# A recurrent cell between two expert layers: the states' products with the queries on TensorE, in batches of four steps

### What does this kernel compute?

```python
# x: (2, 1024, 128), all float32
def cell(x, W_in, W_k, W_v, W_q, W_beta, b_beta, W_out):          # H = 8 heads, N = 32
    xp = silu(x @ W_in.T)
    k, v, q = proj(W_k), proj(W_v), proj(W_q)                     # (t, b, 8, 32) each
    beta = sigmoid(proj(W_beta) + b_beta)
    S = zeros(b, h, n, n)
    for t in range(1024):
        kn = k[t] / (norm(k[t]) + 1e-6)
        delta = v[t] - einsum('bhij,bhj->bhi', S, kn)
        S = tanh(beta[t][..., None] * S + delta[..., None] * kn[..., None, :])
        Sq = einsum('bhij,bhj->bhi', S, q[t])
        out[t] = Sq * silu(Sq)
    return out.reshape(b, t, 256) @ W_out.T

def ffn(x):                                                       # 64 experts of width 64, the best 8 per token
    aff = x @ centroids.T
    chosen = top8(aff + biases)
    w = sigmoid(aff[chosen]); w = w / (sum(w) + 1e-8)
    routed = sum over chosen e of w[e] * (silu(x @ W_up[e]) @ W_down[e])
    return silu(x @ Ws_up) @ Ws_down + routed

x = x + 0.5 * ffn(layernorm(x))
x = x + cell(layernorm(x))
x = x + 0.5 * ffn(layernorm(x))
return x
```

### What was edited?

The query product on VectorE, its loads of broadcast queries (QB) from memory and the row sums on TensorE go. Instead, after each four steps TensorE transposes the four new states (`turn`), VectorE copies the transposes from PSUM to ST in two instructions of 256 columns (`turned_copy`), and TensorE multiplies each with 16 columns of queries, laid out as blocks with zeros between them (`ask`). VectorE takes the 32-row blocks that matter from PSUM, four times per half tile (`take`), and builds the blocks of queries once per tile (`cell_inputs`, n of 10 to 13). The states and keys now lie interleaved, two groups by turns. VectorE's `outer` of the second half stands ahead of the odd slot's work. TensorE's work is ordered by slots. The FFN sums of both FFNs share one PSUM bank, and several slot numbers move.

```diff
-CELL_OUT_ACT, CELL_OUT_DVE = 28, (31, 40)
+CELL_OUT_ACT, CELL_OUT_DVE, CELL_OUT_PE = 15, (17, 21), 18
+BATCH = 4
+NBATCH = STEPS // BATCH
+PER_HALF = NBATCH // 2
+TURN_AT, COPY_AT, ASK_AT, TAKE_AT = 1, (5, 7), 7, (10, 11, 12, 13)
...
-INPUTS_DVE = (0, 1, 2, 3, 12, 14, 15, 16, 18)
-INPUTS_ACT = (4, 6, 11, 12, 13, 15, 16)
+INPUTS_DVE = (0, 1, 2, 3, 12, 14, 15, 16, 18, 19, 20, 21, 23)
+INPUTS_ACT = (4, 6, 11, 13, 15, 16)
+INPUTS_PE = (3, 5, 7)
...
+        ST = sb("ST", [P, 2, BATCH, P])
+        SR = sb("SR", [P, RING, WS])
...
-                    for done, count, rows_dram, width, src, stored in (
...
+                    sp.wait_ge(pd, k * PD + 8)
+                    for b in range(B):
+                        sp.dma_start(key_rows[:, :, 66 * b:66 * b + 66].rearrange("s t w -> t s w"),
+                                     KT[b * STEPS:(b + 1) * STEPS, :, 2 * b:2 * b + 66]).then_inc(k_stored, 16)
+                    sp.wait_ge(k_stored, 32 * (k + 1))
                     for r in range(NGRP):
                         if there(k - 1):
 
-                            sp.wait_ge(pq_done, (k - 1) * STEPS + GRP * (r + 1))
...
+                            sp.wait_ge(outer_done, (k - 1) * 2 * STEPS + 2 * GRP * (r + 1))
+                        for s in range(4):
+                            steps = slice(GRP * r, GRP * r + GRP)
+                            sp.dma_start(KB[N * s:N * s + N, steps, :].rearrange("p t w -> p (t w)"),
+                                         key_rows[s, steps].rearrange("t w -> (t w)").partition_broadcast(N)).then_inc(kb_in[r], 16)
...
-            def row_sums(j, first, steps, part=0, parts=1):
...
-                    ins = pe.matmul(cell_ps[:, G * first:G * (first + steps)],
-                                    IDENT[:], PQ[:, first // HALF, c, first % HALF:first % HALF + steps, :],
...
+            def turn(j, b):
+
+                if j > 0 or b > 0:
+                    pe.wait_ge(turned_copied, 2 * (j * NBATCH + b))
+                pe.wait_ge(s_done, j * 2 * STEPS + 2 * BATCH * (b + 1) + 2)
+                for i in range(BATCH):
+                    ins = pe.transpose(turned_ps[:, P * i:P * i + P], SR[:, (b * BATCH + i) % RING, 2:130], IDENT[:])
+                ins.then_inc(turned, 1)
+
+            def ask(j, b):
+
+                if b == 0:
+                    pe.wait_ge(pd, (j + 1) * PD)
+                if b % PER_HALF == 0 and j + b > 0:
+                    pe.wait_ge(sq_taken, 4 * (2 * j + b // PER_HALF))
+                pe.wait_ge(turned_copied, 2 * (j * NBATCH + b + 1))
+                for i in range(BATCH):
+                    t = b * BATCH + i
+                    ins = pe.matmul(asked_ps[:, 16 * (t % HALF):16 * (t % HALF) + 16], ST[:, b % 2, i, :],
+                                    QBLK[:, j % 2, t, :, :], start=True, stop=True)
+                ins.then_inc(asked, 1)
...
+            def background(k, slot):
+                if ffns(k):
+                    for number, first, span, sums_at in passes(k):
+                        if slot == first:
+                            start_pass(number)
+                        for e in range(CH):
+                            if slot == chunk_slot(first, span, e):
+                                chunk(number, e)
+                for j, batches, at in ((k - 2, range(NBATCH - 1, NBATCH), 0), (k - 1, range(NBATCH - 1), 2 * BATCH)):
+                    for b in batches:
+                        if there(j) and slot == at + 2 * BATCH * b * (at > 0) + TURN_AT:
+                            turn(j, b)
+                        if there(j) and slot == at + 2 * BATCH * b * (at > 0) + ASK_AT:
+                            ask(j, b)
+                if there(k - 2) and slot == CELL_OUT_PE:
+                    cell_output(k - 2)
+                for n in range(GT):
+                    if there(k - 2) and slot == route_slots(k)[2][n]:
+                        gate_step(1, k - 2, n + 1)
+                    if there(k) and there(k + 1) and slot == ROUTE_PE[0][n]:
+                        gate_step(0, k + 1, n + 1)
+                for n in range(PT):
+                    if there(k) and slot == INPUTS_AT + INPUTS_PE[n]:
+                        cell_inputs(k, n + 1)
 
             def iteration(k):
-                last = isinstance(k, int) and k == LAST_CELL
...
+                for slot in range(2 * STEPS):
+                    background(k, slot)
...
-                        act.wait_ge(q_stored, 64 * k)
-                    act.copy(QT[:], kq_ps[:, M:2 * M]).then_inc(pa, 1)
...
-                g = 2 * h + hh
-                ins = act.activation(QS[:, g, :], SR[:, (t - 1) % RING, g, 0:N], ACT.Identity,
+                ins = act.activation(QS[:, h, :, hh], half_of(SR, (t - 1) % RING, h).rearrange("p (j g) -> p g j", g=2)[:, hh, :], ACT.Identity,
...
+                elif n >= 10:
+                    g = n - 10
+                    b, rows = g // 2, slice(STEPS * (g // 2), STEPS * (g // 2) + STEPS)
+                    if n == 10 and k == 0:
+                        dve.wait_ge(pool_consts, 3)
+                        dve.wait_ge(q_cleared, 1)
+                        dve.tensor_reduce(MASK[:], IDENT[:].rearrange("p (j h) -> p h j", h=2), AX.X, ALU.add).then_inc(mask_built, 1)
+                        dve.wait_ge(mask_built, 1)
+                    elif n == 10 and k >= 2:
+                        dve.wait_ge(asked, (k - 1) * NBATCH)
+                    dve.tensor_scalar(QBLK[rows, k % 2, :, g, :].rearrange("p t s -> p s t"),
+                                      query_ps[rows, :].rearrange("p (s b t) -> p s b t", b=B, t=STEPS)[:, :, b, :],
+                                      MASK[rows, g % 2:g % 2 + 1], None, ALU.mult).then_inc(pd, 1)
...
-                for g in (2 * h, 2 * h + 1):
-                    ins = dve.tensor_tensor_reduce(PR[:, g, :], SR[:, (t - 1) % RING, g, :], KB[:, t, g, :], 1.0, 0.0,
-                                                   ALU.mult, ALU.add, DEL[:, g:g + 1])
+                for hh in range(2):
+                    g = 2 * h + hh
+                    ins = dve.tensor_tensor_reduce(PR[:, g, :], rows_of(SR, (t - 1) % RING, h)[:, hh, :], rows_of(KB, t, h)[:, hh, :],
+                                                   1.0, 0.0, ALU.mult, ALU.add, DEL[:, g:g + 1])
                 ins.then_inc(delta_done, 1)
 
             def outer(j, t, h):
                 dve.wait_ge(delta_done, n_of(j, t, h))
-                dve.tensor_tensor(WT[:, g_of(h), :], KB[:, t, g_of(h), 0:N],
-                                  DEL[:, g_of(h)].unsqueeze(2).to_broadcast([P, 2, N]), ALU.mult).then_inc(outer_done, 1)
+                dve.tensor_tensor(WT[:, h, :, :], half_of(KB, t, h).rearrange("p (j g) -> p j g", g=2),
+                                  DEL[:, 2 * h:2 * h + 2].unsqueeze(1).to_broadcast([P, N, 2]), ALU.mult).then_inc(outer_done, 1)
 
             def add(j, t, h):
                 dve.wait_ge(outer_done, n_of(j, t, h))
                 dve.wait_ge(bs_done, n_of(j, t, h))
-                dve.tensor_tensor(UU[:, g_of(h), :], QS[:, g_of(h), :], WT[:, g_of(h), :], ALU.subtract).then_inc(u_done, 1)
...
-            def times_q(j, t):
...
-                dve.tensor_tensor(PQ[:, t // HALF, :, t % HALF, :].rearrange("p n g -> p g n"), SR[:, t % RING, :, 0:N], QB[:, t, :, :], ALU.mult).then_inc(pq_done, 1)
...
-            def last_row_sums(j):
...
-                dve.tensor_reduce(cell_ps[:, G * quarter:G * STEPS], PQ[:, 1, :, quarter - HALF:HALF, :].rearrange("p n t g -> p (t g) n"),
-                                  AX.X, ALU.add).then_inc(sq_done, 1)
+                dve.tensor_tensor(UU[:, h, :, :], QS[:, h, :, :], WT[:, h, :, :], ALU.subtract).then_inc(u_done, 1)
+
+            def turned_copy(j, b, half):
+                dve.wait_ge(turned, j * NBATCH + b + 1)
+                if half == 0 and j * NBATCH + b >= 2:
+                    dve.wait_ge(asked, j * NBATCH + b - 1)
+                dve.tensor_copy(ST[:, b % 2, 2 * half:2 * half + 2, :].rearrange("p i m -> p (i m)"),
+                         turned_ps[:, 256 * half:256 * half + 256]).then_inc(turned_copied, 1)
+
+            def take(j, half, s):
+
+                dve.wait_ge(asked, j * NBATCH + PER_HALF * (half + 1))
+                rows = slice(N * s, N * s + N)
+                dve.tensor_copy(SQ[rows, HALF * half:HALF * half + HALF, :],
+                                asked_ps[rows, :].rearrange("p (t g s) -> p t g s", g=G, s=4)[:, :, :, s]).then_inc(sq_taken, 1)
...
+                for j, batches, at in ((k - 2, range(NBATCH - 1, NBATCH), 0), (k - 1, range(NBATCH - 1), 2 * BATCH)):
+                    for b in batches:
+                        for half in range(2):
+                            if there(j) and slot == at + 2 * BATCH * b * (at > 0) + COPY_AT[half]:
+                                turned_copy(j, b, half)
+                for s in range(4):
+                    if there(k - 1) and slot == STEPS + TAKE_AT[s]:
```

(109 more changed lines are left out.)

58 lines of the change are left out of this document (20 added, 38 removed).

### Where does the old version spend its time?

How to read it: one execution, slowest core, us unless ns; L and a number is a source line. 1 busy time by engine, 2 the same in 40 slices (tenths; PEclk the granted TensorE clock), 3 DMA queues, 4 the chain that set the end, 5 groups by cost and what they waited for, 6 DMA issues and landing times.

```text
span 1740.2 us, 40962 instructions
## 1 busy us (share of the span) xinstructions
PE 1194.1 (69%) x7062; PEld 1018.7 (59%) x7062; DVE 1600.4 (92%) x14615; ACT 1544.5 (89%) x7142; POOL 57.5 (3%) x72
## 2 busy tenths in 40 slices
PE   6564748677684867758486784858768485875586
PEld 6454737575563756646375664647656364765485
DVE  4699999999999999999999999999999999998984
ACT  3599999999999999999999999999999999998972
POOL 0000000000000000000000000000000000000000
PEclk9686769889696988969698796979879697997797
DMA  5715335090623609063270805417081441807100
GB/s 120 171 34 132 75 82 124 10 198 5 146 59 71 137 8 200 2 132 76 54 154 7 192 11 117 91 40 168 5 178 28 106 102 30 178 3 165 41 2 4
DMA packets 78838, 150.38 MB, mean 86 GB/s; under 512 B 53040, under 2 KB 62192, under 8 KB 62192
## 3 DMA queue, kind: packets, MB, share of 16 engines
q1 hardware_dynamic: 78576, 147.77, 39.1%
HBM read 142.41 MB, written 5.31 MB: 85 GB/s over the span
## 4 chain that ended last, share of the span: by engine, by line
DVE 57%; issue 13%; DMA 9%; PE 8%; ACT 7%; SPq 4%; POOL 2%; POOLq 0%; DVEq 0%; ACTq 0%
DVE PR L720 14%; DVE UU L732 11%; DVE WT L726 10%; DVE HG L665 8%; DMA QB<-query_rows 7%; DVE PQ L740 6%; DVE DEL L720 5%; ACT QS L524 3%; SPq L257 2%; DMA key_rows<-KT 2%; PE acc L339 2%; PE cell_ps L365 2%; POOL KSS L292 2%; ACT SR L531 2%; SPq L247 1%
## 5 line engine op out<-in xcount | busy, mean ns | idle before, releaser
L524 ACT ACTIVATE QS<-SR,BT 128x32 f32<-128x32 f32 x4032 | 1055.8, 310 | 11.2
L720 DVE CUSTOM_DVE_ANT_0 PR<-SR,KB 128x33 f32<-128x33 f32 x4096 | 612.1, 186 | 44.4 <-ACT SR L531 31.9
L531 ACT ACTIVATE SR<-UU 128x64 f32<-128x64 f32 x2048 | 516.2, 252 | 82.8 <-DVE UU L732 57.8
L339 PE MATMUL acc<-WD,HG 128*128 128x128 f32 x2048 | 364.5, 294 | 161.1 <-DVE HG L665 157.2
L726 DVE TENSOR_TENSOR WT<-KB,DEL 128x64 f32<-128x64 f32 x2048 | 443.1, 216 | 12.1 <-issue 0.3
L732 DVE TENSOR_TENSOR UU<-QS,WT 128x64 f32<-128x64 f32 x2048 | 439.9, 215 | 1.7 <-issue 1.3
L339 PEld LDWEIGHTS acc<-WD,HG 128*128 128x128 f32 x2048 | 286.1, 195 | 241.7 <-DVE HG L665 237.3
L740 DVE TENSOR_TENSOR PQ<-SR,QB 128x128 f32<-128x128 f32 x1024 | 380.8, 372 | 11.2 <-DMA QB<-query_rows 10.8
L720 DVE DVE_READ_ACCUMULATOR2_ANT DEL<- 128x1 f32 x4096 | 328.0, 80 | 0.7
L365 PE MATMUL cell_ps<-PQ,IDENT 128*128 128x128 f32 (+1 forms) x2048 | 279.9, 277 | 0.0
L365 PEld LDWEIGHTS cell_ps<-PQ,IDENT 128*128 128x128 f32 x2048 | 266.7, 193 | 15.9 <-issue 5.3
(11 more groups left out here) (108 smaller groups left out, 1075.4 us busy)
## 6 DMA issues: line engine op xcount, KB each, us to landing
KB<-key_rows SPq DMA_DIRECT2D x256, 264.0 KB, 14.0
QB<-query_rows SPq DMA_DIRECT2D x256, 256.0 KB, 16.9
key_rows<-KT SPq DMA_DIRECT2D x64, 33.0 KB, 2.4
WU<-in_w_up SPq DMA_DIRECT2D x4, 512.0 KB, 6.8
WD<-in_w_down SPq DMA_DIRECT2D x4, 512.0 KB, 7.3
query_rows<-QT SPq DMA_DIRECT2D x64, 32.0 KB, 2.0
XA<-in_x SPq DMA_DIRECT2D x32, 32.0 KB, 2.1
out_y<-OT SPq DMA_DIRECT2D x32, 32.0 KB, 1.9
```

Of the source, the lines that this page charges most:

```text
L339: ins = pe.matmul(acc[u][:, 0:D], HG[:, e % DEEP, u, :], WD[:, e, :], start=(e == 0), stop=False)
L524: ins = act.activation(QS[:, g, :], SR[:, (t - 1) % RING, g, 0:N], ACT.Identity, scale=beta[:, hh, h, t:t + 1])
L531: act.activation(SR[:, t % RING, g_of(h), 0:N], UU[:, g_of(h), :], ACT.Tanh).then_inc(s_done, 1)
L720: ins = dve.tensor_tensor_reduce(PR[:, g, :], SR[:, (t - 1) % RING, g, :], KB[:, t, g, :], 1.0, 0.0, ALU.mult, ALU.add, DEL[:, g:g + 1])
```

### How fast was the old version?

| | |
|---|---|
| time, median of 3 runs | 1740.88 us (1740.37 to 1744.03) |
| profiled execution, own time | 1742.06 us |
| its span in the trace | 1740.2 us |
| TensorE busy | 1194.1 us (69%), 7062 matmuls |
| VectorE busy | 1600.4 us (92%), 14615 instructions |
| ScalarE busy | 1544.5 us (89%), 7142 instructions |
| GpSimd busy | 57.5 us (3%) |
| DMA | 150.38 MB, mean 86 GB/s |

### What was predicted before the run?

The loop between VectorE and ScalarE was taken to bound the steady part. Costs of +38, +13 and +11 us against savings of -11, -20, -6 and -4 gave net +21 us, so 1762 us, range 1712 to 1798.

### Faster or slower?

The edit cost 7.8% of the run time.

The kernel takes 1877.31 us (median of 4 runs, 1876.33 to 1878.2) against 1741.09 us before: a ratio of 1.0778, with a 95% interval of 1.0764 to 1.0791, or 136 us more. The profiled execution has a span of 1876.4 us.

What follows compares the result with a forecast made beforehand.

Steps and rivals of the forecast that it cites:

- 62 us on copies, takes and blocks: VectorE's added instructions: +38 us for about 320 copies, +13 for half of 128 takes, +11 for half of the query blocks.
- the product stood in a gap: VectorE's PQ, while half 0 waits for ScalarE's tanh: its 1024 x 0.22 = 225 us are not 225 us of time.
- a copy holds VectorE like the gate of the same shape: Each 256-column PSUM copy priced like HG, 0.34 us, overrunning the gap by 0.12 us; about 320 copies count, +38 us.
- half of the takes are hidden: VectorE: half of the 128 takes stand in even slots, outside the gap, at about 0.2 us each, +13 us.
- half of the query blocks are hidden: VectorE's 64 query blocks: half exposed, 32 x 0.34 = +11 us.
- 41 us come back: Savings: QB waits -11, odd-slot route and input work now in the gap -20, ScalarE's QT copy -6, VectorE's last row sums -4.
- TensorE stays off the path: PE's transposes replace 2048 row-sum matmuls and stay off the path; no time put on them.
- The other side: If a copy holds VectorE no longer than PQ, the +38 us falls away, near 1724 us; faster by over 0.2%: 0.33.
- A stall of TensorE in its new order: PE stalling in its new slot order would push the time up, against the faster case; no size or chance given.

### Why the direction was right and the time was not

The change replaces a product of states and queries, one VectorE instruction per step, by transposes and small matmuls on TensorE; VectorE copies the transposes (512 copies of 256 PSUM columns), takes the results (128 takes of 32 partitions) and builds query blocks (64 instructions). The forecast was 1762 us, slower by 21 us, with 1712 to 1798 as its range. Measured were 1877.31 us, 136 us slower. The forecast's sum put 62 us on copies, takes and blocks; cutting them gave back 137 us one by one and 130 us at once. It also put nothing on TensorE, and the start of each tile, where TensorE holds the others up, became 2.5 us longer, about 40 us in 16 tiles as an estimate. These are the steps that failed.

**The main cause** is what VectorE's new instructions hold in its queue while the recurrent state waits there. With copies of 16 columns instead of 256 the kernel took 1809.77 us (one run), 70 us less; with one take of four 1838.76 us, 39.5 us less; with one query block of four 1850.96 us, 28 us less; with all three cuts 1746.41 us, 1.0032 (1.002 to 1.0044) of the time before, against 1.0778 for the full change. (These savings come from ratios to runs of the kernel before made beside each variant, so they differ by up to 3 us from the plain differences of the times.) So these instructions are worth as much as the whole loss. The cost at the start of the tiles is still in the kernel with the three cuts, and what the change saves elsewhere about pays for it.

**That the product stood in a gap** of the loop between VectorE and ScalarE, so that its 225 us of queue time were not 225 us of time: right in the main. In the kernel before, a product cut from 128 to 8 elements, which shortens the queue by 93 us, took 27 us off (0.9847, 0.9831 to 0.9864): three tenths of the cut showed, where the forecast's sum credited nothing. This is the mechanism that explains why the change could gain so little.

**That a copy holds VectorE like the gate of the same shape** (the FFN's elementwise product), 0.34 us, and overruns the gap by 0.12 us: right. The median hold is 0.334 us, and the next delta comes 0.74 us after UU instead of 0.61. Mis-sized was how many overruns count: 320 of 512 were priced, 38 us. In quiet steps with a copy (26, 27, 30 and 31 of a tile's 64) a step became 0.11 us longer than with the product, which for 512 would be 56 us, as an estimate. Making all copies narrow gave 70 us, 0.14 us each; one reason that it is more: a narrow copy also leaves the queue earlier than the product did (0.118 against 0.215 us). Copies also met other added instructions in the same step: in the trace of the change a take stands right behind a copy at 843.42. The Trainium skill (VectorE: DVE Perf Modes, Why PSUM operands drop a tier) says that any PSUM operand keeps an fp32 instruction in the slowest mode, 1×; the trace agrees, as the one-input copy holds the queue as long as the two-input gate (medians of 0.334 and 0.333 us).

**That half of the takes are hidden, at 0.2 us each, 13 us**: wrong, in the price and in the overlap. Taking away 96 of 128 gave 39.5 us, 0.41 us each. Takes on partitions from 32 up neither overlap the instruction ahead of them nor let the next one overlap; at that price nothing of a take was hidden. The Trainium skill states this (VectorE: DVE Perf Modes, Two Vector instructions with no wait between them): an instruction whose operands start in another group of 32 partitions than those of the instructions before it is held, and "starts only when every earlier Vector instruction has finished." The trace agrees on both sides of a take: in the trace of the change 0.03 us lie between the end of the copy that starts at 842.97 and the take behind it, and 0.03 us between the take and UU.

**That half of the query blocks are hidden, at 0.34 us each, 11 us**: wrong. They move 256 columns like the gate, on half the partitions, but last 645 ns on average, against 0.41 us of the gate of 128 x 256; 48 of them cost 28 us, 0.58 us each, so hardly any of it was hidden. They write with a step of 64 bytes; whether that is why they last so long was not separated.

**That 41 us come back** from the query loads, odd slots, the ScalarE copy and the last row sums, **and that TensorE stays off the path**: the savings are there in part. With the three cuts, the steps outside 1 to 12 take 1.8 us a tile less than before, 29 us in all as an estimate, with the product's own share in it; the four terms were not measured one by one. The second half is wrong and ate the savings. The forecast set the transposes against the 2048 row-sum matmuls that go and left out the 2048 matmuls of the products with the queries: TensorE's busy time rose from 1194.1 to 1450.7 us. At the start of a tile TensorE works at the lower of its two clock levels (0.50 granted in 827.5 to 832.5 us, 1.2 instead of 2.4 GHz, while it is busy without a pause), with products of the tile before ahead of the FFN pass and transposes behind its first four chunks. After the change, timeline:

```profile
827.36 1.89 PE L395 MATMUL asked_ps<-QBLK,ST 128*128 128x16 f32 x8 [0.98 <-DVE ST L766]
...
829.09 1.20 PE L339 MATMUL up<-XT,WU 128*128 128x256 f32 x2
...
831.18 0.38 ACT L482 ACTIVATE HS<-up 128x256 f32<-128x256 f32 x1 [2.18 <-PE up L340]
...
831.95 0.19 DVE L748 CUSTOM_DVE_ANT_0 PR<-SR,KB 128x33 f32<-128x33 f32 x1 [2.62 <-ACT SR L543]
...
835.97 0.42 DVE L766 COPY ST<-turned_ps 128x256 f32<-128x256 f32 x1 [1.66 <-PE turned_ps L383]
```

The same place before the change:

```profile
768.69 0.38 ACT L465 ACTIVATE HS<-up 128x256 f32<-128x256 f32 x1 [0.65 <-PE up L327]
...
769.46 0.19 DVE L720 CUSTOM_DVE_ANT_0 PR<-SR,KB 128x33 f32<-128x33 f32 x1 [1.05 <-ACT SR L531]
```

ScalarE waits 2.18 us for the first chunk instead of 0.65, the recurrence waits behind it, and VectorE waits again for the transposes: 2.5 us a tile in steps 1 and 2. The low clock is not new there (0.54 granted in 766.5 to 771.5 us before), but now it counts. In tiles 4 to 13 after the change, steps 1 and 2 take 6.41 us where the clock rose 4.6 us after the tile's start and 7.94 us where it rose after 7.7 us, with the others on a line between, about half a microsecond for each later one; before the change they take 4.32 to 5.24 us, with the rise at 4.6 to 5.3 us, and show no such line. With those products and transposes put later, steps 1 and 2 became 2.9 us shorter, but only 6 us came back in all (1872.85 us): the takes came later too, TensorE stood idle 1.5 us for them in each tile, the granted clock fell again, and the tanh waited up to 2.1 us. How much of the 2.5 us an order without that wait could save stays open.

**The other side** that was named, a copy that holds VectorE no longer than the product, did not come: the copy held it 0.334 us, the product 0.215. A stall of TensorE in its new order was named too, as something that would push the other way, but without a price; it came.

**Rival causes.** That the interleaved layout of states and keys slows every step is not borne out: with the new layout and the three cuts, steps 24 to 31 average 1.53 us; before they took 1.54 us, and 1.52 us with the narrow product.

### What carries over to other kernels?

In a loop that two engines share, price each instruction by what it adds between a result and its next use, not by the busy share: an instruction inside a gap of the loop costs little to keep and gives back only a part when it is cut (27 of 93 us here), and a longer one put into the same gap costs its overrun every time. Price set-up instructions (three quarters of the 128 takes and 64 blocks were worth 67 of the 136 us) from rows of their own form: partitions, steps and neighbours, not element counts alone. When work moves to an engine with a low busy share, look at the stretch in which that engine has a backlog, here the start of each tile, at the lower clock. And when an instruction is moved later to clear one wait, look at who waits for it: the takes that came four slots later stopped TensorE for 1.5 us a tile.

### What was not expected of the hardware?

In this case VectorE's instructions whose partitions start elsewhere than their neighbours' did not overlap with these: takes of 32 x 128 have their successor after 0.20 us when they start at partition 0 and after 0.32 us when they start at 32, 64 or 96, and query blocks of 64 x 256 after 0.49 us at partition 0 and 0.68 us at partition 64 (medians, at durations of 0.27 to 0.30 and 0.63 to 0.65 us).
